# Second attention: one group of ten value rounds, and twenty places for exponentials, eight of them in another tensor's memory

## The chip, the cores and the metric

The kernel runs on one core of one Trainium2 chip. The metric is the device time of one execution in microseconds; the time before is the median of three runs.

## The reference, cut to what matters

Two batches of 1024 tokens with 256 features go through four parts, each followed by a residual sum and a layer norm: a differential attention, a gated feed-forward part with a Hadamard transform, a second attention, and a mixture of experts. The change touches the second attention alone:

```python
q = split_heads(x @ Wq + bq)        # 16 heads of 16 features
k = split_heads(x @ Wk + bk)
v = split_heads(x @ Wv + bv)
attn = jnp.einsum('bhqd,bhkd->bhqk', q, k) / jnp.sqrt(jnp.float32(HEAD_DIM))
attn = attn + alibi
attn = jnp.where(causal, attn, jnp.finfo(jnp.float32).min)
p = jax.nn.softmax(attn, axis=-1)
out = jnp.einsum('bhqk,bhkd->bhqd', p, v)
...
return out @ Wo + bo
```

## The kernel before, in words

Each engine has its own list of instructions, written out by hand, and semaphores between the lists. Nothing reorders a list: an instruction that waits holds up all behind it on its engine.

The 16 heads of the second attention are handled as eight pairs for each batch b. `slot1(p)` gives the order of the work in the slot of pair p as tokens, a letter and a number, and TensorE, ScalarE and VectorE each walk through the same tokens and do their own part of each. One slot holds the work of two or three pairs at once:

- `a0` to `a17` are scores of the next pair, queries on the partitions. TensorE makes them (`score_piece`, L1186) in three banks in turn, and VectorE takes the largest of each row (`row_max`, L2087 with the causal mask, L2091 without). A piece `aj` may start when VectorE is done with `a(j-3)`.
- `m0`, `m1`: VectorE puts the largest values of half the rows together (`max_cols`, L2100, L2103, L2105). `n0`, `n1`: TensorE turns these (`max_rows`, L1204), and ScalarE copies them into the rows of the stacked queries QS (L1613), so that the next scores come out with the largest already taken off.
- `t0` to `t17` are turned scores of this pair, keys on the partitions. TensorE makes them (`score_piece_t`, L1224, in the last pair with a masking product ahead of it, L1220) in three other banks; ScalarE takes the exponential into a place of PT (`weights1`, L1621); GpSimd zeroes the future in pieces on the diagonal (`cut_future`, L2421), but for the last pair.
- `v` and `w` are value products (`weigh_values`, L1246): four products run side by side in four column strips of the array, 32 columns each, and such a round is issued ten times for a pair, into one bank. `v_rounds` says which, `ROUNDS_V` cuts them into groups. Each product is issued as two matmuls, so a group of three rounds is 24 of them in the profile. `v` is of this pair, `w` the last group of the pair before.
- `c0`: ScalarE copies the finished bank out (L1632). `o0`: TensorE turns the copy (L1259), and VectorE divides by the sums (L2115, L2122).

Before pair 0, a list of its own (`FIRST1`) makes the projections (U), the values (V), all the a, m and n of pair 0 and its t0 to t3. Slot 0 holds no w, c or o; the last pair's slot (7) no a, m or n; and what is called slot 8 holds the last group, c and o.

PT has 12 places of 512 columns and a pair makes 18 pieces, so an exponential waits until the group that last reads its place is done (`pt_free`).

The order of a slot:

```python
order = """a0 a1 a2 t0 t1 t2 a3 w3 c0 a4 t3 t4 a5 t5 a6 a7 t6 o0 a8 t7 a9 a10 t8 t9 v0 a11 m0 t10 a12
           a13 v1 t11 t12 a14 t13 a15 t14 n0 a16 a17 t15 v2 m1 t16 t17 n1""".split()
```

Of the kernel before, what the change touches and what calls it, by code (L numbers as in the profile page):

```python
# [24 lines left out]
F32 = mybir.dt.float32  # L25
# [4 lines left out]
ACT = mybir.ActivationFunctionType  # L30
# [3 lines left out]
P = 128  # L34
B, T, HID = 2, 1024, 256
NT = T // P
KC = HID // P
HALF = 512
# [26 lines left out]
PIECES1, TURNED1, FIRST_HALF = 18, 18, 5  # L65
RING1 = 3
PT_COLS = 12 * 512
A_FREE = 1024
ROUNDS_V = (2, 2, 3, 3)
GROUPS_V = len(ROUNDS_V)  # L70
MAX_ROW = 0
SHIFT1 = 96.0
MAX_COLS = SLOT1 + 2
SCALE1 = float(D1 ** -0.5)
# [20 lines left out]
def build(nc, d):  # L95
    with ExitStack() as ctx:
        program(nc, d, ctx)


def program(nc, d, ctx):  # L100
    def sem(name):
        return ctx.enter_context(nc.semaphore(name))

    def sb(name, shape, dt=F32, scope=ctx):
        return scope.enter_context(nc.sbuf_tensor(name, shape, dt))
# [6 lines left out]


    X = sb("X", [P, NT, ROW])
    XT_h = sb("XT_h", [P, KC, T], F32R)
    XT_l = sb("XT_l", [P, KC, T], F32R)
    ident_r = sb("ident_r", [P, P], F32R)
# [95 lines left out]
    Vs = sb("Vs", [P, NT, HEADS1, 32], F32, s)  # L213
# [28 lines left out]
    with ExitStack() as s:  # L242
        QK_h = sb("QK_h", [P, 4, T], F32R, s)
        QK_l = sb("QK_l", [P, 4, T], F32R, s)
        PT = sb("PT", [P, PT_COLS], F32, s)
# [152 lines left out]
    t_used = sem("t_used")  # L398
# [19 lines left out]
    def tile(i, n=P):  # L418
        return slice(i * n, (i + 1) * n)
# [61 lines left out]
    def bank1(i):  # L481

        return ps[i // 2][:, tile(i % 2, HALF)]

    def slot1(p):

        order = """a0 a1 a2 t0 t1 t2 a3 w3 c0 a4 t3 t4 a5 t5 a6 a7 t6 o0 a8 t7 a9 a10 t8 t9 v0 a11 m0 t10 a12  # L490
                   a13 v1 t11 t12 a14 t13 a15 t14 n0 a16 a17 t15 v2 m1 t16 t17 n1""".split()
        tokens = [(x.rstrip("0123456789"), int(x.lstrip("abcdefghijklmnopqrstuvwxyz"))) for x in order]
        late = (("w", GROUPS_V - 1), ("c", 0), ("o", 0))
        if p == 0:
            return [t for t in tokens if t not in late and (t[0] != "t" or t not in FIRST1)]
        if p == PAIRS1 - 1:
            return [t for t in tokens if t[0] not in ("a", "m", "n")]
        return list(late) if p == PAIRS1 else tokens
# [33 lines left out]
    def x_bank(k, j):  # L532

        return ps[X_BANKS[k][j // 2]][:, tile(j % 2, HALF)]
# [46 lines left out]
    for j, piece in enumerate(T_PIECES):  # L581
        at = 0
# [4 lines left out]
    def diagonals(j):  # L587

        starts = itertools.accumulate([z - a for n, kb, a, z in T_PIECES[j]], initial=0)
        return [at // P for at, (n, kb, a, z) in zip(starts, T_PIECES[j]) if a == kb * P]  # L590
# [3 lines left out]
    def v_rounds(c):  # L594


        if c in (0, 3):
            n = 0 if c == 0 else 1
            return [(0, n, 0), *((kb, 1 - n, 3) for kb in range(2)), (1, n, 0), *((kb, 1 - n, 3) for kb in range(2, NT))]
        n = c - 1  # L600
        return [*((kb, n, 1) for kb in range(4)), *((kb, 1 - n, 2) for kb in range(6))]

    def v_group(k):

        first = sum(ROUNDS_V[:k])
        return [(r, c, *v_rounds(c)[r]) for r in range(first, first + ROUNDS_V[k]) for c in range(4)]

    def v_needs(k):
        return {T_AT[n, kb, q][0] for r, c, kb, n, q in v_group(k)}

    V_LAST = [max(k for k in range(GROUPS_V) if j in v_needs(k)) for j in range(TURNED1)]
    PT_SLOTS = PT_COLS // HALF

    def pt_free(p, j):

        g = TURNED1 * p + j - PT_SLOTS
        return None if g < 0 else GROUPS_V * (g // TURNED1) + V_LAST[g % TURNED1]

    def pt_slot(p, j):
        return (TURNED1 * p + j) % PT_SLOTS * HALF  # L620

    def n_level(j):
        return max(2 * (a // HALF) + n + 1 for n, kb, a, z in T_PIECES[j])
# [19 lines left out]
    def _(sp):  # L643
# [89 lines left out]
        def store(b):  # L733
            for q in range(STORES):
                sp.wait_ge(ln_done, LN_B * b + LN_B - NT + (q + 1) * (NT // STORES))
                t = slice(q * (NT // STORES), (q + 1) * (NT // STORES))
                sp.dma_start(d["out"][b].rearrange("(t p) n -> p t n", p=P)[:, t], X[:, t, 0:HID]).then_inc(out_done, 16)

# [21 lines left out]
        for b in range(B):  # L760
# [6 lines left out]
            sp.wait_ge(out_done, 16 * STORES * b + 1)  # L767
            sp.dma_start(X[:, :, 0:HID], d["x"][b].rearrange("(t p) n -> p t n", p=P)).then_inc(xd_in, 16)
            if b == 0:
# [53 lines left out]
    def _(pe):  # L823
# [7 lines left out]
        def transpose_x(b, k, h):  # L831

            for j in (2 * h, 2 * h + 1):
# [6 lines left out]
                for c in range(KC):  # L840
                    for r in range(2):
                        mm = nc.tensor.transpose(x_bank(k, j)[:, c * 2 * P + r * P:c * 2 * P + (r + 1) * P],
                                                 (X if k else Xn)[:, 2 * j + r, tile(c)], ident[:] if b or k else ident_raw[:])
                mm.then_inc(xt_ps, 1)
# [384 lines left out]
        def attn1_pair(b, p):  # L1229
            G = PAIRS1 * b + p  # L1230

            def weigh_values(p, k):

                G = PAIRS1 * b + p
                pe.wait_ge(t_used, TURNED1 * G + max(v_needs(k)) + 1 + RING1)
                if p < PAIRS1 - 1:
                    pe.wait_ge(p_cut, len(CUT) * (G - b) + sum(j <= max(v_needs(k)) for j in CUT))
                if k == 0:
                    pe.wait_ge(ots_done, G + 1)
                if k == 0 and p == 0:  # L1240
                    pe.wait_ge(vb_done, NT * b + NT)
                for r, c, kb, n, q in v_group(k):
                    cut = P if kb == 2 * q + 1 else 0
                    j, off = T_AT[n, kb, q]
                    at = pt_slot(p, j) + off
                    mm = nc.tensor.matmul(bank1(6)[32 * c:32 * c + 32, n * 2 * P + cut:(n + 1) * 2 * P],  # L1246
                                          Vs[:, kb, 2 * p + n, :], PT[:, at + cut:at + 2 * P], start=r == 0, stop=True,
                                          skip_group_check=True, tile_position=(0, 32 * c))
                mm.then_inc(pv1_done, 1)

            def output(G):

                pe.wait_ge(ots_done, G + 2)
                if p < PAIRS1:
                    pe.wait_ge(n_done, 4 * G + 8)
                else:
                    pe.wait_ge(o1_done, G)
                for blk in range(4):
                    mm = nc.tensor.transpose(bank1(7)[:, tile(blk)], OTs[:, tile(blk)], ident[:])  # L1259
                mm.then_inc(o_ps, 1)  # L1260

            for kind, n in slot1(p):
                if kind == "a":
                    score_piece(b, p + 1, n)
                elif kind == "t":
                    score_piece_t(b, p, n)
                elif kind == "n":
                    max_rows(b, p + 1, n)
                elif kind == "v":
                    weigh_values(p, n)  # L1270
                elif kind == "w":
                    weigh_values(p - 1, n)
                elif kind == "o":
                    output(G - 1)
# [84 lines left out]
    def _(act):  # L1359
# [254 lines left out]

        def weights1(b, p, n):

            free, at = pt_free(p, n), pt_slot(p, n)
            if free is not None:
                act.wait_ge(pv1_done, GROUPS_V * PAIRS1 * b + free + 1)
            act.wait_ge(t_ready, TURNED1 * (PAIRS1 * b + p) + n + 1)  # L1620
            nc.scalar.activation(PT[:, at:at + HALF], bank1(RING1 + n % RING1), ACT.Exp, scale=SCALE1).then_inc(t_used, 1)  # L1621

        def attn1_pair(b, p):
            G = PAIRS1 * b + p
# [83 lines left out]
    def _(dve):  # L1708
# [8 lines left out]
        def residual(b, k, t, y):  # L1717
            return nc.vector.tensor_tensor(X[:, t, 0:HID], y, X[:, t, 0:HID], ALU.add)

        def stats(b, k, n, order=tuple(range(NT))):  # L1720
            dve.wait_ge(z_done, LN_B * b + NT * k + n + 1)
            t = order[n]
            nc.vector.bn_stats(st[:, t, :], X[:, t, 0:HID]).then_inc(ln_st, 1)

# [7 lines left out]
        def layernorm(b, k, h):  # L1732
# [5 lines left out]
            for t in range(4 * h, 4 * h + 4):  # L1738
                nc.vector.tensor_scalar(X[:, t, 0:HID], X[:, t, 0:HID], mv[:, t, 0:1], rstd[:, t:t + 1], ALU.subtract,
                                        ALU.mult).then_inc(ln_done, 1)  # L1740
# [571 lines left out]
    def _(pool):  # L2312
# [102 lines left out]
        def cut_future(G, p, j):  # L2415

            blocks = diagonals(j)
            at = pt_slot(p, j)
            part = PT[:, at:at + HALF].rearrange("p (k c) -> p k c", c=P)[:, blocks[0]:blocks[-1] + 1:max(1, blocks[-1])]
            pool.wait_ge(t_used, TURNED1 * G + j + 1 + RING1)  # L2420
            nc.gpsimd.affine_select(part, part, pattern=[[0, len(blocks)], [1, P]], compare_op=ALU.is_ge, fill=0.0, base=0,  # L2421
                                    channel_multiplier=-1).then_inc(p_cut, 1)
# [171 lines left out]
```

## Time and profile before

| what | value |
|---|---|
| median of three runs | 1553.92 us (1553.0 to 1554.9) |
| the profiled execution | 1554.1 us, its span 1552.4 us |
| TensorE busy (matmuls) | 1488.6 us, 96% |
| VectorE busy | 1048.7 us, 68% |
| ScalarE busy | 946.9 us, 61% |
| GpSimd busy | 745.5 us, 48% |
| mean granted TensorE clock | 0.997 |

The busy times are sums over the whole span, and the stages differ. The second attention takes place twice, once for each batch, from about 496 to 647 us and from about 1258 to 1409 us.

### The profile page before, as it was taken

How to read it: one execution, taken by the hardware profiler on the slowest of the kernel's cores; microseconds unless marked ns; L12 is line 12 of the kernel's file. 1: busy time of each engine (PE TensorE's matmuls, PEld its weight loads, DVE VectorE, ACT ScalarE, POOL GpSimd, SP SyncE). 2: the span in 40 equal slices, each digit the busy share in tenths (PEclk: the TensorE clock that was granted, in tenths of full speed). 3: DMA queues.
4: the chain of work that ended last, by engine and by line, in shares of the span. 5: the costliest groups of instructions: out<-in, count | busy, mean ns of one | idle time of the engine just before them, and what ended most of it. 6: DMA issues, size and time to landing. Idle time of an engine off the chain costs nothing.

```text
span 1552.4 us, 30896 instructions
## 1 busy us (share of the span) xinstructions
PE 1488.6 (96%) x10366; PEld 1288.6 (83%) x10366; DVE 1048.7 (68%) x2838; ACT 946.9 (61%) x2060; POOL 745.5 (48%) x785
## 2 busy tenths in 40 slices
PE   8999999999999999899999999999999999999996
PEld 7889989899888677688988899998988876667885
DVE  6667666676736888474676876766766478875656
ACT  5767666675644677553667666666664457775453
POOL 3757647575460222443546375654765322234541
PEclk9999999999999999999999999999999999999998
DMA  4110000102110422134320200000022123313143
GB/s 140 35 69 5 15 28 3 41 5 93 52 64 13 83 49 55 32 114 137 107 85 15 82 5 15 30 14 27 5 94 71 43 50 63 54 33 138 56 137 113
DMA packets 48198, 88.03 MB, mean 57 GB/s; under 512 B 9601, under 2 KB 30481, under 8 KB 46929
## 3 DMA queue, kind: packets, MB, share of 16 engines
q1 hardware_dynamic: 43552, 75.28, 16.8%
q0 software_dynamic: 3744, 10.26, 1.9%
q8 instruction: 75, 1.23, 0.3%
q10 hardware_dynamic: 768, 0.79, 0.2%
q14 instruction: 59, 0.48, 0.1%
HBM read 60.18 MB, written 19.76 MB: 51 GB/s over the span
## 4 chain that ended last, share of the span: by engine, by line
PE 78%; DVE 10%; ACT 4%; issue 4%; POOL 2%; DMA 1%; SPq 0%; ACTq 0%; DVEq 0%; POOLq 0%
PE ps L414 20%; PE ps L416 19%; PE ps L415 19%; PE ps L1246 5%; PE ps L1224 4%; PE ps L952 4%; PE ps L1186 3%; PE ps L878 2%; ACT PT L1621 1%; DVE E L1842 1%; DVE PT_l L1826 1%; POOL xs L2499 1%; DVE masked L2087 1%; DVE nmax_part L2091 1%; DVE X L1982 1%
## 5 line engine op out<-in xcount | busy, mean ns | idle before, releaser
L1459 ACT ACTIVATE E<-E,nmax 128x128 f32<-128x128 f32 (+7 forms) x256 | 198.9, 777 | 122.6 <-DVE nmax L1842 120.4
L2361 POOL TENSOR_SCALAR E<-E,mixc 128x128 f32<-128x128 f32 (+7 forms) x128 | 95.8, 748 | 230.3 <-DVE mixc L1820 229.9
L1621 ACT ACTIVATE PT<-ps 128x512 f32<-128x512 f32 x288 | 155.1, 601 | 61.2 <-PE ps L1224 60.1
L414 PE MATMUL ps<-V_h,PT_h 128*128 128x256 f32 x576 | 165.1, 287 | 4.0 <-DVE O L1831 4.0
L416 PE MATMUL ps<-V_h,PT_l 128*128 128x256 f32 x576 | 162.8, 283 | 0.0
L415 PE MATMUL ps<-V_l,PT_h 128*128 128x256 f32 x576 | 162.6, 282 | 0.0
L1842 DVE CUSTOM_DVE_ANT_1 E<-ps,causal 128x768 f32<-128x768 f32 (+3 forms) x128 | 130.6, 1020 | 33.0 <-PE ps L416 31.7
L414 PE MATMUL ps<-K_h,Q_h 128*128 128x512 f32 (+3 forms) x384 | 141.0, 367 | 1.4 <-DVE Q_l L1764 1.2
L2421 POOL TENSOR_SCALAR_AFFINE_SELECT PT<-PT 128x256 f32<-128x256 f32 (+1 forms) x140 | 49.9, 361 | 179.0 <-ACT PT L1621 177.8
L416 PE MATMUL ps<-K_h,Q_l 128*128 128x512 f32 (+3 forms) x384 | 133.0, 346 | 0.0
L415 PE MATMUL ps<-K_l,Q_h 128*128 128x512 f32 (+3 forms) x384 | 132.8, 346 | 0.0
L2087 DVE CUSTOM_DVE_ANT_0 masked<-ps,causal 128x128 bf16<-128x128 f32 (+3 forms) x256 | 110.3, 487 | 32.7 <-PE ps L1186 32.5
L1826 DVE TENSOR_TENSOR PT_l<-ps,PT_h 128x128 fp32r<-128x128 f32 (+7 forms) x128 | 96.8, 756 | 38.9 <-ACT PT_h L1439 38.1
L1186 PE MATMUL ps<-KS,QS 128*128 128x512 f32 (+3 forms) x384 | 114.6, 374 | 2.9 <-DVE nmax L2087 1.5
L414 PEld LDWEIGHTS ps<-V_h,PT_h 128*128 128x128 f32 x576 | 109.3, 190 | 6.4 <-issue 2.9
L2364 POOL TENSOR_TENSOR E<-E,E 128x384 f32<-128x384 f32 (+3 forms) x80 | 108.5, 1356 | 6.7
L415 PEld LDWEIGHTS ps<-V_l,PT_h 128*128 128x128 f32 x576 | 109.4, 190 | 1.2
L416 PEld LDWEIGHTS ps<-V_h,PT_l 128*128 128x128 f32 x576 | 109.3, 190 | 0.0
L1224 PE MATMUL ps<-QS,KS 128*128 128x512 f32 (+3 forms) x384 | 108.0, 359 | 0.4 <-ACT QS L1613 0.4
L414 PE MATMUL ps<-XT_h,Fw_h 128*128 128x512 f32 x256 | 102.5, 400 | 3.2 <-DVE rank L2197 1.9
L416 PE MATMUL ps<-XT_h,Fw_l 128*128 128x512 f32 x256 | 101.0, 395 | 0.0
L1526 ACT CAST H_h<-Hf 128x512 fp32r<-128x512 f32 x64 | 39.8, 621 | 99.9 <-DVE Hf L1927 98.7
(271 smaller groups left out, 4694.1 us busy)
## 6 DMA issues: line engine op xcount, KB each, us to landing
Wa_raw<-in_wa SPq DMA_DIRECT2D x8, 1024.0 KB, 4.9
Fw_raw<-in_fa SPq DMA_DIRECT2D x32, 256.0 KB, 2.7
E_raw<-in_fe SPq DMA_DIRECT2D x8, 768.0 KB, 7.6
xs<-in_xs SPq DMA_DIRECT2D x2, 2967.0 KB, 12.6
Wa_raw<-in_wo SPq DMA_DIRECT2D x8, 512.0 KB, 3.5
yg<-ys SPq DMA_DIRECT2D x8, 512.0 KB, 5.9
xg<-xs SPq DMA_DIRECT2D x6, 645.0 KB, 8.2
KS<-QK_h SPq DMA_DIRECT2D x56, 64.0 KB
```

The lines of the kernel that those rows point to most:

```text
L414: nc.tensor.matmul(out, a_h, b_h, start=start, stop=False, **kw)
L415: nc.tensor.matmul(out, a_h, b_l, start=False, stop=False, **kw)
L416: return nc.tensor.matmul(out, a_l, b_h, start=False, stop=stop, **kw)
L1186: mm = nc.tensor.matmul(bank1(j % RING1)[:, at:at + z - a], QS[:, 2 * (p % Q_PAIRS) + n, tile(i)], KS[:, p % K_PAIRS, a:z], start=at == 0, ...
L1224: mm = nc.tensor.matmul(bank[:, at:at + z - a], KS[:, p % K_PAIRS, tile(kb)], QS[:, 2 * (p % Q_PAIRS) + n, a:z], start=not diagonal and k ...
L1459: nc.scalar.activation(e[:, 0:w], e[:, 0:w], ACT.Exp, scale=-1.0, bias=nmax[:, s % 4, m:m + 1], accum_out=lsum[:, s % 4, m:m + 1]).then_in ...
L1621: nc.scalar.activation(PT[:, at:at + HALF], bank1(RING1 + n % RING1), ACT.Exp, scale=SCALE1).then_inc(t_used, 1)
L1826: nc.vector.tensor_tensor(PT_l[n % 2][:, 0:w], pt_bank(n, last)[:, 0:w], PT_h[n % 2][:, 0:w].bitcast(F32), ALU.subtract).then_inc(pt_lo, 1)
L1842: nc.vector.tensor_tensor_reduce(out=negated, in0=scores, in1=added, scale=-1.0, scalar=3e38, op0=ALU.add, op1=ALU.min, accum_out=nmax[:, ...
L2087: ins = nc.vector.tensor_tensor_reduce(out=masked[:, j % RING1, cols], in0=scores, in1=causal[:, CAUSAL - (z - a):], scale=-1.0, scalar=3e ...
L2361: nc.gpsimd.tensor_scalar(e2, e2, mixc[:, n % 4:n % 4 + 1], 1.0, ALU.mult, ALU.mult).then_inc(mix_scaled, 1)
L2364: nc.gpsimd.tensor_tensor(e1, e1, e2, ALU.add).then_inc(p_ready, 1)
```

## The change

`ROUNDS_V` becomes one group of ten rounds. All of a pair's value products are then `w0`, in the next pair's slot, and there are no v tokens. The exponentials have 20 places: the 12 of PT and 8 of `PT_more`, a tensor that lies in the memory of `XT_h` and `XT_l` (the transposed x, whose last readers in this stage are the projections and values of `FIRST1`). In the order, t2 moves behind `c0`, because its place is freed by `w0`.

```diff
-ROUNDS_V = (2, 2, 3, 3)
+ROUNDS_V = (10,)
 GROUPS_V = len(ROUNDS_V)
...
     X = sb("X", [P, NT, ROW])
+    with ExitStack() as r:
+        PT_more = sb("PT_more", [P, 2 * KC * T], F32, r)
     XT_h = sb("XT_h", [P, KC, T], F32R)
     XT_l = sb("XT_l", [P, KC, T], F32R)
...
-        order = """a0 a1 a2 t0 t1 t2 a3 w3 c0 a4 t3 t4 a5 t5 a6 a7 t6 o0 a8 t7 a9 a10 t8 t9 v0 a11 m0 t10 a12
-                   a13 v1 t11 t12 a14 t13 a15 t14 n0 a16 a17 t15 v2 m1 t16 t17 n1""".split()
+        order = """a0 a1 a2 t0 t1 a3 w0 c0 t2 a4 t3 t4 a5 t5 a6 a7 t6 o0 a8 t7 a9 a10 t8 t9 a11 m0 t10 a12 a13 t11
+                   t12 a14 t13 a15 t14 n0 a16 a17 t15 m1 t16 t17 n1""".split()
...
-    PT_SLOTS = PT_COLS // HALF
+    PT_OWN, XT_SLOTS = PT_COLS // HALF, KC * T // HALF
+    PT_SLOTS = PT_OWN + 2 * XT_SLOTS
...
-    def pt_slot(p, j):
-        return (TURNED1 * p + j) % PT_SLOTS * HALF
+    def pt_piece(p, j, a=0, z=HALF):
+
+        slot = (TURNED1 * p + j) % PT_SLOTS
+        if slot < PT_OWN:
+            return PT[:, slot * HALF + a:slot * HALF + z]
+        slot -= PT_OWN
+        return PT_more[:, slot * HALF + a:slot * HALF + z]
```

The value products, the exponentials and the cuts then take their operand from `pt_piece`. Lines behind the change move by 7 or 8: L1246 is L1253 in the changed kernel, L1186 is L1194, L1204 is L1212 and L1224 is L1232.

The first place is the beginning of a slot on TensorE (pair 2's): the pieces t0 and t1 (QS, KS: 128x512 x2), t2 (128x128 and 128x384), a3 (KS, QS: 128x512), the group (PT, Vs) and a4. Before:

```order
L1224 MATMUL ps<-QS,KS 128x512 [waits t_used,n_done] x2
L1224 MATMUL ps<-QS,KS 128x128 [waits t_used]
L1224 MATMUL ps<-QS,KS 128x384
L1186 MATMUL ps<-KS,QS 128x512 [waits a_used]
L1246 MATMUL ps<-PT,Vs 32x256 [waits p_cut,t_used]
L1246 MATMUL ps<-PT,Vs 32x256 x7
L1246 MATMUL ps<-PT,Vs 32x128 x4
L1186 MATMUL ps<-KS,QS 128x512 [waits a_used]
```

And with the change, from t0 to a4, without the inner rows of the group:

```order
L1232 MATMUL ps<-QS,KS 128x512 [waits t_used,n_done] x2
L1194 MATMUL ps<-KS,QS 128x512 [waits a_used]
L1253 MATMUL ps<-PT_more,Vs 32x256 [waits ots_done,p_cut,t_used]
L1253 MATMUL ps<-PT_more,Vs 32x256 x3
L1253 MATMUL ps<-PT,Vs 32x256 x8
L1253 MATMUL ps<-PT,Vs 32x128 x4
...
L1253 MATMUL ps<-PT_more,Vs 32x128 x4
L1232 MATMUL ps<-QS,KS 128x128 [waits t_used]
L1232 MATMUL ps<-QS,KS 128x384
L1194 MATMUL ps<-KS,QS 128x512 [waits a_used]
```

The group of 12 products has become one of 40, t2 stands behind it, and a4 behind both.

The second place is the end of that slot on TensorE: a16 and a17 (128x512 x2), t15, the group v2, t16, t17 and the transposes of n1 (nmax_cols). Before:

```order
L1186 MATMUL ps<-KS,QS 128x512 [waits a_used] x2
L1224 MATMUL ps<-QS,KS 128x128 [waits t_used]
L1224 MATMUL ps<-QS,KS 128x384
L1246 MATMUL ps<-PT,Vs 32x256 [waits p_cut,t_used]
L1246 MATMUL ps<-PT,Vs 32x256 x11
L1224 MATMUL ps<-QS,KS 128x128 [waits t_used]
L1224 MATMUL ps<-QS,KS 128x384
L1224 MATMUL ps<-QS,KS 128x256 [waits t_used]
L1224 MATMUL ps<-QS,KS 128x256
L1204 MATMUL ps<-ident_r,nmax_cols 66x128 [waits nm_lo,n_done]
```

And with the change:

```order
L1194 MATMUL ps<-KS,QS 128x512 [waits a_used] x2
L1232 MATMUL ps<-QS,KS 128x128 [waits t_used]
L1232 MATMUL ps<-QS,KS 128x384
L1232 MATMUL ps<-QS,KS 128x128 [waits t_used]
L1232 MATMUL ps<-QS,KS 128x384
L1232 MATMUL ps<-QS,KS 128x256 [waits t_used]
L1232 MATMUL ps<-QS,KS 128x256
L1212 MATMUL ps<-ident_r,nmax_cols 66x128 [waits nm_lo,n_done]
```

The twelve products between t15 and t16 are gone from there, as are the eight of v0 ahead of a11 and the eight of v1 behind a13. The list of VectorE and those of the DMA queues have not changed.

## Rows read from the trace of the kernel before

**Rows 1.** The page's busy time of each engine, share of the span and instructions.
```profile
PE 1488.6 (96%) x10366; PEld 1288.6 (83%) x10366; DVE 1048.7 (68%) x2838; ACT 946.9 (61%) x2060; POOL 745.5 (48%) x785
```
**Rows 2.** Table by stretch: length, busy time of PE, PEld, DVE, ACT, POOL (instructions), clock, DMA.
```profile
600.46:616.34 15.88, 15.65 (x142) 11.17 (x141) 13.20 (x49) 12.21 (x24) 4.13 (x11) 1.00 0.31 75
```
**Rows 3.** TensorE in order of time, slot of pair 5 into 6: start, length, what, [idle before].
```profile
600.46 1.29 PE L1246 MATMUL ps<-PT,Vs 128*32 128x256 f32 x24
601.67 0.50 PE L1186 MATMUL ps<-KS,QS 128*128 128x512 f32 x1
602.01 0.68 PE L1224 MATMUL ps<-QS,KS 128*128 128x128 f32 x3
602.53 0.40 PE L1186 MATMUL ps<-KS,QS 128*128 128x512 f32 x1
602.76 0.39 PE L1224 MATMUL ps<-QS,KS 128*128 128x512 f32 x1
...
605.79 1.07 PE L1246 MATMUL ps<-PT,Vs 128*32 128x256 f32 x16
606.80 0.50 PE L1186 MATMUL ps<-KS,QS 128*128 128x512 f32 x1
...
611.94 1.50 PE L1246 MATMUL ps<-PT,Vs 128*32 128x256 f32 x24 [0.23 <-POOL PT L2421]
613.37 0.79 PE L1224 MATMUL ps<-QS,KS 128*128 128x128 f32 x4
614.00 0.60 PE L1204 MATMUL ps<-ident_r,nmax_cols 128*66 128x128 f32 x4
...
616.01 0.40 PE L1186 MATMUL ps<-KS,QS 128*128 128x512 f32 x1
616.34 1.29 PE L1246 MATMUL ps<-PT,Vs 128*32 128x256 f32 x24
```
**Rows 4.** VectorE in order of time, the same slot.
```profile
602.32 0.69 DVE L2087 CUSTOM_DVE_ANT_0 masked<-ps,causal 128x512 bf16<-128x512 f32 x1 [0.39 <-PE ps L1186]
...
609.94 0.29 DVE L2087 CUSTOM_DVE_ANT_0 masked<-ps,causal 128x128 bf16<-128x128 f32 x1 [0.35 <-PE ps L1186]
...
613.09 0.17 DVE L2105 SCALAR_TENSOR_TENSOR nmax_cols<-nmax,nmax_cols 128x8 fp32r<-128x8 f32 x1
615.04 0.29 DVE L2087 CUSTOM_DVE_ANT_0 masked<-ps,causal 128x128 bf16<-128x128 f32 x1 [1.77 <-PE ps L1186]
...
618.20 0.69 DVE L2087 CUSTOM_DVE_ANT_0 masked<-ps,causal 128x512 bf16<-128x512 f32 x1 [0.40 <-PE ps L1186]
```
**Rows 5.** TensorE, then VectorE, in order of time, pair 0's slot.
```profile
519.35 0.63 PE L1204 MATMUL ps<-ident_r,nmax_cols 128*66 128x128 f32 x4 [0.67 <-DVE nmax_cols L2105]
...
521.25 0.50 PE L1186 MATMUL ps<-KS,QS 128*128 128x512 f32 x1 [0.46 <-DVE nmax L2087]
...
519.12 0.17 DVE L2105 SCALAR_TENSOR_TENSOR nmax_cols<-nmax,nmax_cols 128x8 fp32r<-128x8 f32 x1
520.41 0.29 DVE L2087 CUSTOM_DVE_ANT_0 masked<-ps,causal 128x128 bf16<-128x128 f32 x1 [1.12 <-PE ps L1186]
...
523.10 0.69 DVE L2087 CUSTOM_DVE_ANT_0 masked<-ps,causal 128x512 bf16<-128x512 f32 x1
```
**Rows 6.** TensorE at the ends of slots 0, 6 and 7; ScalarE, three exponentials in a row.
```profile
534.67 0.60 PE L1204 MATMUL ps<-ident_r,nmax_cols 128*66 128x128 f32 x4
...
629.88 0.60 PE L1204 MATMUL ps<-ident_r,nmax_cols 128*66 128x128 f32 x4
...
631.64 1.29 PE L1246 MATMUL ps<-PT,Vs 128*32 128x256 f32 x24
...
645.11 1.29 PE L1246 MATMUL ps<-PT,Vs 128*32 128x256 f32 x24 [0.88 <-ACT PT L1621]
...
616.18 1.58 ACT L1621 ACTIVATE PT<-ps 128x512 f32<-128x512 f32 x3
```
**Rows 7.** Table by stretch, from the end of the first list into pair 0's slot.
```profile
517.80:526.50 8.70, 7.18 (x29) 4.03 (x28) 7.48 (x28) 3.63 (x7) 0.41 (x1) 1.00 0.58 97
```

More of the change, by code:

```diff
@@ L1244, in weigh_values @@
                     j, off = T_AT[n, kb, q]
-                    at = pt_slot(p, j) + off
                     mm = nc.tensor.matmul(bank1(6)[32 * c:32 * c + 32, n * 2 * P + cut:(n + 1) * 2 * P],
-                                          Vs[:, kb, 2 * p + n, :], PT[:, at + cut:at + 2 * P], start=r == 0, stop=True,
+                                          Vs[:, kb, 2 * p + n, :], pt_piece(p, j, off + cut, off + 2 * P), start=r == 0, stop=True,
                                           skip_group_check=True, tile_position=(0, 32 * c))
@@ L1615, in weights1 @@
         def weights1(b, p, n):
-            free, at = pt_free(p, n), pt_slot(p, n)
+            free = pt_free(p, n)
             if free is not None:
@@ L1620, in weights1 @@
             act.wait_ge(t_ready, TURNED1 * (PAIRS1 * b + p) + n + 1)
-            nc.scalar.activation(PT[:, at:at + HALF], bank1(RING1 + n % RING1), ACT.Exp, scale=SCALE1).then_inc(t_used, 1)
+            nc.scalar.activation(pt_piece(p, n), bank1(RING1 + n % RING1), ACT.Exp, scale=SCALE1).then_inc(t_used, 1)
         def attn1_pair(b, p):
@@ L2417, in cut_future @@
             blocks = diagonals(j)
-            at = pt_slot(p, j)
-            part = PT[:, at:at + HALF].rearrange("p (k c) -> p k c", c=P)[:, blocks[0]:blocks[-1] + 1:max(1, blocks[-1])]
+            part = pt_piece(p, j).rearrange("p (k c) -> p k c", c=P)[:, blocks[0]:blocks[-1] + 1:max(1, blocks[-1])]
             pool.wait_ge(t_used, TURNED1 * G + j + 1 + RING1)
```

## The prediction

> **What bounds the kernel now.** I read the page's busy times first, then the stage that the change touches. TensorE is busy 96% of the span [rows 1], which says that it is the bound on average and nothing of this stage. So the second view is a table by stretch, for one slot of the second attention (from one group w3 to the next, 15.88 us): TensorE 15.65 us busy, VectorE 13.20, ScalarE 12.21 [rows 2]. TensorE is full here as well, but VectorE has only 2.7 us to spare, and the order of the tokens is fixed, so what matters is when those 2.7 us are asked for.
>
> The third view is TensorE's order of time in that slot [rows 3]. The reader is to see four visits to the value products, 1.21 us (w3, two whole rounds and a half one: 600.46 to 601.67), 1.01 (v0, two whole rounds), 1.43 (v2, three) and, as w3 less one whole round, 0.78 (v1). A whole round is 1.43 less 1.01, some 0.43 us; a half one (128 columns) some 0.21. So ten rounds, eight whole and two half, are 3.86, and each visit holds some 0.15 that is no round. Around a visit the neighbours are slower too: a product of 512 columns steps in 0.23 (602.53 to 602.76), but the one ahead of a visit takes 0.33 (616.01 to 616.34) and the one behind it 0.34 (601.67 to 602.01). One visit thus costs 0.15 + 0.10 + 0.11 = 0.36 us of edges.
>
> The fourth view is VectorE's order of time in the same slot [rows 4]. It starts piece a4 at 602.32, ends m1 at 613.26 (613.09 and 0.17), and is idle for 0.35 us of that: the chain from a4 to the end of m1 is 10.6 us of VectorE's own work. It idles 1.77 us from m1 to the next a0, and 0.40 before a4, because TensorE is at w3 then. The last view is the slot of pair 0, where no group of values runs until v0 [rows 5]: there TensorE waits for VectorE, 0.67 us before n1 (for the last step of m1) and 0.46 before a3 (for a bank that VectorE holds). Without value products in between, TensorE is ahead of VectorE. So the stage is balanced: the value products are now the filler while VectorE works.
>
> **The change part by part.** Edges: of four visits in each pair three go, 3 x 0.36 = 1.08 us of TensorE's work. That is a gain only where TensorE is what the others wait for; the rest of the sum asks whether it still is.
>
> The places for exponentials, 8 of them in the transposed x's memory: nothing reads or writes that memory from the last products V7 until after the attention, and the exponentials lose waits rather than gain any. I cost them at nothing. The wait of t2 onward for w0 is new: ScalarE stands at c0 until all ten rounds are done, with t2 to t17 behind it. From w0's end it has one copy, 16 exponentials and the two casts of n0. Three exponentials take 1.58 us in a row [rows 6], so 0.49 each and 0.60 for one alone. Taking all 19 instructions as alike, that is 9.3 us in a row, and 11.4 if each stood alone, less than the 11.5 us that VectorE needs from the same moment (below). Covered, by 0.1 to 2.2 us. POOL's cuts follow the exponentials and are covered with them; the DMA queues only wait for exponentials, and get more time.
>
> The order is what costs. One slot of the new order, from the end of m1 (time 0):
> - n1 starts at 0.06 (519.35 against 519.29, [rows 5]).
> - n1 to w3 is 2.34 us now (614.00 to 616.34), with t2 in it; t2 has the shape of t3, 0.29 (602.01 to 602.53 is t3 and one product of 0.23). Without t2: 2.05. But a3 needs the bank of a0: VectorE starts a0 1.12 after m1's end, and a3 starts 0.84 after that (520.41 to 521.25, [rows 5]), so at 1.96, and w0 0.33 behind it: 2.29.
> - w0 is 3.86 + 0.15 = 4.01: over at 6.30.
> - t2 with the edge is 0.40: a4 starts at 6.70 and reaches VectorE 0.55 later (0.40 for the product, and the 0.15 that lie between 601.67 + 0.50 and 602.32): 7.25.
> - VectorE's chain from a4 to m1: 10.6, so 17.85.
>
> VectorE has done a0 to a3 by 3.9 (618.20 less 0.40, counted from its a0 at 615.04, is 2.76 us, and a0 is at 1.12), so it stands idle for 3.35 us where it now stands 0.40. The slot becomes 17.85 against 15.88: **+1.97 us**. TensorE's gain of 1.08 does not show: with 14.6 us of work left it idles 3.3 us of the slot, before n1 and in short waits for banks.
>
> The sum for one of the two batches:
> - Pair 0: no value product at all. VectorE is the bound: a4 starts at 523.10 [rows 5], and the chain without an output (10.6 - 0.7) ends at 533.1, so n1 starts at 533.15 instead of 534.67 [rows 6], and w0 another 0.1 earlier: **-1.6**.
> - The five slots from the group of pair 1's slot to that of pair 6's: 5 x 1.97 = **+9.85**.
> - The sixth, into the last pair's slot: there are no pieces a, so n1 to the group is 1.76 us now (629.88 to 631.64, [rows 6]) and some 1.35 without t2 and its mask: 17.85 - 2.29 + 0.06 + 1.35 = 16.97 against 15.30 (616.34 to 631.64): **+1.67**.
> - The last pair's slot: 13.47 us now (631.64 to 645.11), with stalls for exponentials. New: w0 4.01; t2, 0.40 with the edge and some 0.4 for its mask and its end; then 16 exponentials at 0.49 and 0.2 to the group behind, 12.8: **-0.65**.
> - The end: all ten rounds stand alone behind the last exponential instead of three: 4.01 - 1.21 = **+2.8**.
>
> Together +12.1, and for both batches, which run the same order, +24.2 us. The profiled execution took 1554.1 us (span 1552.4), 0.2 above the median of 1553.92, so I add to the median: 1578.
>
> **Bounds of the unknown terms.** The length of a group of ten rounds is in no row. From below it is the rounds alone, 3.86; from above four visits end to end, 1.21 + 1.01 + 0.78 + 1.43 = 4.43. I take 4.01, nearest to w3's own form. That is -0.15 to +0.4 us in each of 14 groups: -2 to +6. VectorE's chain of 10.6 us holds some short waits that may go, 0.3 in each of 12 slots: -4. A piece that arrives late costs as much again: +4.
>
> **The rivals.**
> A, the edges decide, and the kernel is faster. The mechanism: TensorE stays the bound, since VectorE catches up with the pieces that it gets late. For it: TensorE is 98% busy in the slot [rows 2]. Price: -1.08 in six slots, with the first, seventh and last terms as above (-1.6, -0.65, +2.8): -5.9 in a batch, -12 in all, so 1542. The Trainium skill says that a change of the tiling mode drains TensorE ("TensorEngine Tiling (Array Packing)", Tiling Modes, Key Properties), and that the engine with the highest occupancy is to be improved first ("Perfetto Trace Analysis", Identifying the Most-Contended Engine); by both the change is a gain, and the 0.36 us of edges agree with the first. Against A: it decides only where VectorE gets from a4 to m1 within 15.88 - 1.08 - 7.25 = 7.55 us, and the rows show 10.6. The waits in pair 0's slot show the same from the other side.
>
> B, the clock. TensorE now waits in every slot, and if the granted clock fell to the lower of its two levels (1.2 of 2.4 GHz) there, products would take twice as long. Of TensorE's 15.65 us some 8.5 lie behind the group and would become 17, so the slot 6.30 + 17 = 23.3, another 5.5 us in each of 12: near 1645. Against it: where TensorE waited in the same way, 7.18 of 8.70 us busy from 517.8 on, the granted clock was 1.00 [rows 7]; new slots would be about 83% busy too. The Trainium skill warns of idle gaps between bursts of matmuls for this reason ("TensorE: Matmul & The Clock Gate", Why this matters for your kernels).
>
> C, the filler goes but VectorE's idle time is smaller than worked out, since 2.7 us of idle time a slot are there already. Then VectorE's own work of 13.2 with the 1.12 before a0 alone would make the slot 14.3, and TensorE's 14.8 the bound: that is A again. With half of the 3.35 us saved the slot is 16.2, and the kernel near 1558. Against it: the order is fixed, a4 stands behind w0 on TensorE, and VectorE has nothing else in its list.
>
> **How the numbers follow.** The forecast, 1578, gets 0.88; A 0.05, B 0.03, C 0.04. The forecast's own bounds, +24.2 with -6 to +10, are 1572 to 1588; I open the lower end to 1570 for part of C. About 0.2% (3 us) is what a measurement of this kernel can tell from no change. A is faster, 0.05; C is split between same (0.02) and slower; the rest is slower: 0.93.
>
> **What would show it.** Right: in the table by stretch a slot between groups of 17.5 to 18.2 us with VectorE still near 13.2 busy; one row of 80 value products in 4.0 us; an idle time of 3 us or more in VectorE before a4, released by TensorE; TensorE's wait of over 1 us before the transposes n1, released by VectorE's m1; ScalarE's copy waiting some 3 us for the value products. Wrong: slots under 16.5, or the same wait before n1 released by ScalarE or POOL; a granted clock under 1.00 in the stage.

## The result, and the profile after

The changed kernel took 1586.08 us (median of eight runs, 1582.58 to 1588.3) against 1553.81 for the kernel before: a ratio of 1.0205, 95% interval 1.0194 to 1.0216. That is 32.3 us slower, inside the range given and 8 us above the number. The profiled execution took 1583.78 us, its span 1582.0, which is 29.6 more than the span of before; the terms below are of that one.

The table by stretch, for one slot from group to group, then for the slot behind it, and for 4.1 us around the end of that one. The columns are those of [rows 2].

```profile
588.56:606.61 18.05, 16.07 (x141) 11.00 (x140) 13.24 (x49) 12.31 (x24) 4.27 (x11) 1.00 0.27 47
```
```profile
606.61:625.75 19.14, 17.16 (x142) 12.01 (x141) 14.01 (x53) 12.54 (x25) 4.20 (x12) 0.92 0.21 53
622.30:626.40 4.10, 4.03 (x21) 2.99 (x25) 2.59 (x13) 2.24 (x4) 1.06 (x3) 0.58 0.02 4
```

The slot is 18.05 us instead of 15.88 [rows 2], with VectorE as busy as before (13.24 against 13.20). TensorE's busy time reads 16.07 us in it, more than before (15.65) and not the 14.6 of the forecast, so it is idle for 1.98 us and not for 3.3. The saved edges do not show in this column. Busy time also depends on how the products are spaced: with the same instructions, e2_half_max below reads 14.98. The second slot is longer by 1.1, and its granted clock is 0.92; in the 4.1 us around its end it is 0.58, so TensorE spent most of them at the lower of its two levels.

TensorE in order of time, the end of the first of these slots and the start of the next, then the end of that one:

```profile
604.31 0.60 PE L1212 MATMUL ps<-ident_r,nmax_cols 128*66 128x128 f32 x4 [1.56 <-DVE nmax_cols L2112]
604.66 1.06 PE L1194 MATMUL ps<-KS,QS 128*128 128x128 f32 x6
...
606.61 1.07 PE L1253 MATMUL ps<-PT_more,Vs 128*32 128x256 f32 x16
...
610.64 0.55 PE L1232 MATMUL ps<-QS,KS 128*128 128x128 f32 x2
611.03 0.40 PE L1194 MATMUL ps<-KS,QS 128*128 128x512 f32 x1
...
615.44 0.50 PE L1194 MATMUL ps<-KS,QS 128*128 128x512 f32 x1 [0.31 <-DVE nmax_part L2098]
...
622.37 0.67 PE L1212 MATMUL ps<-ident_r,nmax_cols 128*66 128x128 f32 x4 [1.57 <-DVE nmax_cols L2112]
622.73 1.81 PE L1194 MATMUL ps<-KS,QS 128*128 128x128 f32 x6
```

The reader is to see three things. The group is one visit, 606.61 to 610.64, 4.03 us. TensorE waits 1.56 us before n1 for VectorE's last step of m1, where it had no wait before [rows 3], and 0.31 for a bank. And the six products of a0 to a2, 1.06 us behind the first wait, take 1.81 behind the second.

VectorE in the slot of the first row, at its two waits (a4 and a0), and ScalarE's copy c0 in the slot behind it:

```profile
593.52 0.69 DVE L2094 CUSTOM_DVE_ANT_0 masked<-ps,causal 128x512 bf16<-128x512 f32 x1 [3.45 <-PE ps L1194]
...
605.35 0.29 DVE L2094 CUSTOM_DVE_ANT_0 masked<-ps,causal 128x128 bf16<-128x128 f32 x1 [1.19 <-PE ps L1194]
```
```profile
610.78 0.59 ACT L1639 COPY Wv_raw<-ps 128x512 f32<-128x512 f32 x1 [3.54 <-PE ps L1253]
```

VectorE now idles 3.45 us before a4 (0.40 before, [rows 4]) and 1.19 before a0 (1.77 before). Between these two it has no idle time that the timeline lists: its chain is what the slot waits for. The page's chain of waits points the same way for the whole span, where VectorE's share has gone from 10% (first line, before) to 18% (second line, after):

```profile
PE 78%; DVE 10%; ACT 4%; issue 4%; POOL 2%; DMA 1%; SPq 0%; ACTq 0%; DVEq 0%; POOLq 0%
```
```profile
PE 71%; DVE 18%; ACT 4%; issue 3%; POOL 1%; DMA 1%; SPq 0%; ACTq 0%; DVEq 0%; POOLq 0%
```

### The profile page after: what moved, and what is told of

Same layout as the page of the kernel before. It is cut to its first block, busy times and chain, and to the rows that moved or that the text cites. A ratio compares the mean times of both kernels' runs of the same rounds, so it can differ in the third digit from the quotient of the medians.

```text
span 1582.0 us, 30838 instructions
## 1 busy us (share of the span) xinstructions
PE 1496.2 (95%) x10366; PEld 1290.2 (82%) x10366; DVE 1049.0 (66%) x2838; ACT 947.8 (60%) x2060; POOL 745.9 (47%) x785
## 3 DMA queue, kind: packets, MB, share of 16 engines
q1 hardware_dynamic: 43552, 75.28, 16.4%
## 4 chain that ended last, share of the span: by engine, by line
PE 71%; DVE 18%; ACT 4%; issue 3%; POOL 1%; DMA 1%; SPq 0%; ACTq 0%; DVEq 0%; POOLq 0%
PE ps L416 19%; PE ps L418 19%; PE ps L417 19%; DVE nmax_part L2098 5%; PE ps L1253 4%; DVE masked L2094 4%; PE ps L960 4%; PE ps L886 2%; DVE E L1849 1%; PE ps L1194 1%; DVE PT_l L1833 1%; POOL xs L2505 1%; PE ps L1232 1%; DVE X L1989 1%; PE ps L850 1%
## 5 line engine op out<-in xcount | busy, mean ns | idle before, releaser
L1194 PE MATMUL ps<-KS,QS 128*128 128x512 f32 (+3 forms) x384 | 124.6, 393 | 7.8 <-DVE nmax_part L2098 3.8
L1232 PE MATMUL ps<-QS,KS 128*128 128x512 f32 (+3 forms) x384 | 108.1, 359 | 0.9 <-ACT PT L1628 0.4
L1628 ACT ACTIVATE PT<-ps 128x512 f32<-128x512 f32 x176 | 95.1, 600 | 19.8 <-PE ps L1232 19.0
L1194 PEld LDWEIGHTS ps<-KS,QS 128*128 128x128 f32 x384 | 67.1, 193 | 48.6 <-DVE nmax_part L2098 29.5
L417 PE MATMUL ps<-XT_l,Fw_h 128*128 128x512 f32 x256 | 100.5, 393 | 0.0
```

What stands on the lines that cost most here:

```text
L417: nc.tensor.matmul(out, a_h, b_l, start=False, stop=False, **kw)
L1194: mm = nc.tensor.matmul(bank1(j % RING1)[:, at:at + z - a], QS[:, 2 * (p % Q_PAIRS) + n, tile(i)], KS[:, p % K_PAIRS, a:z], start=at == 0, ...
L1232: mm = nc.tensor.matmul(bank[:, at:at + z - a], KS[:, p % K_PAIRS, tile(kb)], QS[:, 2 * (p % Q_PAIRS) + n, a:z], start=not diagonal and k ...
L1628: nc.scalar.activation(pt_piece(p, n), bank1(RING1 + n % RING1), ACT.Exp, scale=SCALE1).then_inc(t_used, 1)
```

## The experiments

My theory was the forecast's: VectorE has nothing to do while TensorE is in a long group, and the fixed order gives that time back nowhere. The rivals: the twenty places, ScalarE held at c0, the lower clock, and the number of visits with their edges. All medians below stand beside runs of the kernel before on the same chip (medians of 1554.5 to 1555.0); the change itself stands beside 1553.81.

**The places alone (e1_places).** The changed kernel with the groups and the order of before:

```diff
-ROUNDS_V = (10,)
+ROUNDS_V = (2, 2, 3, 3)
...
-        order = """a0 a1 a2 t0 t1 a3 w0 c0 t2 a4 t3 t4 a5 t5 a6 a7 t6 o0 a8 t7 a9 a10 t8 t9 a11 m0 t10 a12 a13 t11
-                   t12 a14 t13 a15 t14 n0 a16 a17 t15 m1 t16 t17 n1""".split()
+        order = """a0 a1 a2 t0 t1 t2 a3 w3 c0 a4 t3 t4 a5 t5 a6 a7 t6 o0 a8 t7 a9 a10 t8
+                   t9 v0 a11 m0 t10 a12 a13 v1 t11 t12 a14 t13 a15 t14 n0 a16 a17 t15 v2 m1 t16 t17 n1""".split()
```

> The twenty places alone: four groups and the order of the kernel before, with eight places in the transposed x's memory. My theory (VectorE starved behind the long group) expects the time of the kernel before, 1554 within 3 us, and slots of 15.9 us: exponentials only lose waits. A rival that blames the places (their memory, or exponentials that now run at another time) expects a good part of the 32 us lost, 1565 or more.

Measured: 1554.67 us, ratio 1.0001 (0.9992 to 1.0010). The places cost nothing, and alone they bring nothing.

**VectorE's chain shortened (e2_half_max).**

```diff
-                    ins = nc.vector.tensor_reduce(dst, scores, AX.X, ALU.max, negate=True)
+                    ins = nc.vector.tensor_reduce(dst, scores[:, 0:HALF // 2], AX.X, ALU.max, negate=True)
```

> The changed kernel with VectorE's eight plain reductions of a pair over 256 of their 512 columns: the row maxima of one half of those columns are left out, so VectorE's chain from a4 to m1 is shorter by 8 x some 0.27 = 2.1 us (a reduction steps in 0.60; a piece of 256 columns in 0.345). My theory expects every slot shorter by just that, 18.05 to about 15.9 us, and the list ahead of pair 0 and pair 0's slot too: 8 x 2.1 in each batch, near 1552. A rival in which ScalarE, held at c0 until the group is done with t2 to t17 behind it, sets the slot expects slots of 18 us still and under 5 us gained, from the list ahead of pair 0. A rival in which TensorE's work sets it expects the same as that.

Measured: 1555.41 us. The table by stretch and VectorE's two waits in that slot:

```profile
580.72:596.88 16.16, 14.98 (x142) 11.16 (x141) 11.04 (x49) 12.13 (x24) 4.27 (x11) 1.00 0.30 52
```
```profile
585.68 0.69 DVE L2094 CUSTOM_DVE_ANT_0 masked<-ps,causal 128x512 bf16<-128x512 f32 x1 [3.46 <-PE ps L1194]
...
595.62 0.29 DVE L2094 CUSTOM_DVE_ANT_0 masked<-ps,causal 128x128 bf16<-128x128 f32 x1 [1.19 <-PE ps L1194]
```

VectorE's busy time falls by 2.20 us (13.24 to 11.04) and the slot by 1.89 (18.05 to 16.16), while both waits stay, 3.46 and 1.19. ScalarE's and TensorE's instructions are the same, so neither sets the slot. I had 15.9 and 1552; of the 0.3 us missing in a slot, 0.16 is a new wait of VectorE for o0, and no row here places the rest.

**TensorE kept busy ahead of n1 (e3_keep_clock).**

```diff
-                if p == 0:
-                    keep_clock(bank1(7), 6)
+                keep_clock(bank1(7), 6)
```

> The changed kernel, and TensorE computes six products of 512 columns into the bank of n1 before it waits there, in every slot as it does already for pair 0; 6 x 0.23 = 1.4 us of the 1.57 us that it waits there anyway. If the lower clock after that wait is the part of the loss that my sum lacks, the granted clock is 1.00 in every slot, no slot is over 18.2 us, and the time is 1578 to 1582, 4 to 8 us less than the change. If the clock costs nothing that counts, it stays at 1586 within 2 us. If the products lengthen the wait, it is slower than the change.

Measured: 1581.29 us, all five runs between 1581.17 and 1581.81. TensorE's order of time at one n1, and the two slots in the table by stretch that answer to those of the changed kernel:

```profile
603.38 1.66 PE L836 MATMUL ps<-ident_r 128*128 128x512 f32 x6
604.99 0.63 PE L1211 MATMUL ps<-ident_r,nmax_cols 128*66 128x128 f32 x4
```
```profile
589.32:607.31 17.99, 17.57 (x147) 12.03 (x147) 13.24 (x49) 12.28 (x24) 4.28 (x11) 1.00 0.28 48
607.31:625.29 17.98, 17.55 (x147) 12.02 (x146) 13.24 (x49) 12.29 (x24) 4.18 (x11) 1.00 0.22 57
```

The idle time before n1 is filled, the granted clock is 1.00 in both, all ten whole slots of the two batches are 17.97 to 17.99 us, and the median is 4.8 us below the change (5.9 when each is taken against its own runs of before: 26.3 us slower here, 32.3 for the change). This also takes away the change's scatter of 5.7 us between runs. Not all of the gain is the clock: TensorE starts n1 0.06 us after m1's end here (604.93 to 604.99) and 0.15 after it in the change, and the slots are 17.98 us where the change's undisturbed ones are 18.05, some 0.9 us in the kernel. So the lower clock is some 4 to 5 us of the loss at the median, a part that my sum lacked, and 26 us of the loss are not the clock.

**Two groups (e4_seven_three).**

```diff
-ROUNDS_V = (10,)
+ROUNDS_V = (7, 3)
...
-        order = """a0 a1 a2 t0 t1 a3 w0 c0 t2 a4 t3 t4 a5 t5 a6 a7 t6 o0 a8 t7 a9 a10 t8 t9 a11 m0 t10 a12 a13 t11
-                   t12 a14 t13 a15 t14 n0 a16 a17 t15 m1 t16 t17 n1""".split()
+        order = """a0 a1 a2 t0 t1 t2 a3 w1 c0 a4 t3 t4 a5 t5 a6 a7 t6 o0 a8 t7 a9 a10
+                   t8 t9 a11 m0 t10 a12 a13 t11 t12 a14 t13 a15 t14 n0 a16 a17 t15 m1 t16 t17 v0 n1""".split()
```

> Twenty places and two groups: seven rounds of this pair right before n1, where TensorE waits 1.57 us for VectorE, and the last three behind a3 as in the kernel before, with t2 ahead of them again. My theory: the wait of VectorE before a4 is 0.4 again instead of 3.45; the seven rounds with their edges (3.2 us) fill the 1.57 us before n1 and put 1.6 us more before a0. The slot is 18.05 - 3.05 + 1.6 = 16.4 us, and with 12 slots and the shorter end (three rounds alone, 2.8 us less in a batch) the kernel takes 1558 to 1566. A rival in which the number of visits sets the time (two instead of one) expects more than 1586.

Measured: 1556.35 us, ratio 1.0010 (1.0001 to 1.0020). One slot, and VectorE's waits in it:

```profile
585.02:601.35 16.33, 15.91 (x142) 10.99 (x141) 13.24 (x49) 12.32 (x24) 4.23 (x11) 1.00 0.29 52
```
```profile
600.05 0.29 DVE L2094 CUSTOM_DVE_ANT_0 masked<-ps,causal 128x128 bf16<-128x128 f32 x1 [2.52 <-PE ps L1194]
...
603.21 0.69 DVE L2094 CUSTOM_DVE_ANT_0 masked<-ps,causal 128x512 bf16<-128x512 f32 x1 [0.40 <-PE ps L1194]
```

The slot came out as worked out (16.33, I had 16.4): 3.05 us less before a4, 1.33 more before a0. The time is 1.7 us better than my range. I take that for the clock: v0 stands where TensorE waited before n1, and the whole slots of the first batch are all 16.32 or 16.33 us. That is argued; no run separates it. With one visit more than the change it is 30 us faster, so the number of visits is not what counts.

**t2 ahead of a3 (e7_t2_ahead).**

```diff
-        order = """a0 a1 a2 t0 t1 a3 w0 c0 t2 a4 t3 t4 a5 t5 a6 a7 t6 o0 a8 t7 a9 a10 t8 t9 a11 m0 t10 a12 a13 t11
-                   t12 a14 t13 a15 t14 n0 a16 a17 t15 m1 t16 t17 n1""".split()
+        order = """a0 a1 a2 t0 t1 t2 a3 w0 c0 a4 t3 t4 a5 t5 a6 a7 t6 o0 a8 t7 a9
+                   a10 t8 t9 a11 m0 t10 a12 a13 t11 t12 a14 t13 a15 t14 n0 a16 a17 t15 m1 t16 t17 n1""".split()
```

> The changed kernel with t2's product ahead of a3 again, so that a4 is the first thing behind the group; its exponential still waits for c0. My theory: a4 comes 0.29 us earlier after the group, and the group as much later less the 0.15 that a3 waited, so the slot is 17.8 to 17.9 instead of 18.05 and the kernel 1581 to 1585. If what ScalarE does behind c0 set the slot, t2's exponential could start at once behind the copy, and the slot would be 0.4 us or more shorter, under 1580.

Measured: 1582.80 us, undisturbed slots of 17.80 us. ScalarE has t2's scores long before c0 there, and 0.25 us a slot is gained: the upper end of my sum (0.15 to 0.25), and short of the 0.4 or more that a hold at c0 would give back. So the hold is covered, as the forecast had it; the stronger evidence is e2_half_max.

**v2 later in the kernel before (e6_v2_late).**

```diff
-        order = """a0 a1 a2 t0 t1 t2 a3 w3 c0 a4 t3 t4 a5 t5 a6 a7 t6 o0 a8 t7 a9 a10 t8 t9 v0 a11 m0 t10 a12
-                   a13 v1 t11 t12 a14 t13 a15 t14 n0 a16 a17 t15 v2 m1 t16 t17 n1""".split()
+        order = """a0 a1 a2 t0 t1 t2 a3 w3 c0 a4 t3 t4 a5 t5 a6 a7 t6 o0 a8 t7 a9 a10 t8
+                   t9 v0 a11 m0 t10 a12 a13 v1 t11 t12 a14 t13 a15 t14 n0 a16 a17 t15 m1 t16 t17 v2 n1""".split()
```

> The kernel before, twelve places, with v2 moved behind t17, right before n1, and nothing else. My theory: TensorE's wait of 0.23 us for the cut before v2 goes, and the slot is 15.4 to 15.7, so 1548 to 1552. If twelve places make exponentials wait for the later v2, the slot grows and the kernel is slower than 1554.

Measured: 1550.15 us, ratio 0.9976 (0.9966 to 0.9987), faster by a little. Its slot is 15.50 us, with TensorE busy for all of it:

```profile
583.08:598.58 15.50, 15.50 (x142) 11.00 (x141) 13.19 (x49) 12.17 (x24) 4.23 (x11) 1.00 0.33 57
```

**Groups where TensorE would wait (e5_four_20, e8_three, e9_four_12).** The changed kernel with four groups again, e5:

```diff
-ROUNDS_V = (10,)
+ROUNDS_V = (2, 2, 3, 3)
...
-        order = """a0 a1 a2 t0 t1 a3 w0 c0 t2 a4 t3 t4 a5 t5 a6 a7 t6 o0 a8 t7 a9 a10 t8 t9 a11 m0 t10 a12 a13 t11
-                   t12 a14 t13 a15 t14 n0 a16 a17 t15 m1 t16 t17 n1""".split()
+        order = """a0 a1 a2 t0 t1 t2 a3 w3 c0 a4 t3 t4 a5 t5 a6 a7 t6 o0 a8 t7 a9 v0 a10
+                   t8 t9 a11 m0 t10 a12 a13 t11 t12 v1 a14 t13 a15 t14 n0 a16 a17 t15 m1 t16 t17 v2 n1""".split()
```

e9 is the kernel before, with its twelve places, in that same order. The changed kernel with three groups, e8:

```diff
-ROUNDS_V = (10,)
+ROUNDS_V = (2, 4, 4)
...
-        order = """a0 a1 a2 t0 t1 a3 w0 c0 t2 a4 t3 t4 a5 t5 a6 a7 t6 o0 a8 t7 a9 a10 t8 t9 a11 m0 t10 a12 a13 t11
-                   t12 a14 t13 a15 t14 n0 a16 a17 t15 m1 t16 t17 n1""".split()
+        order = """a0 a1 a2 t0 t1 t2 a3 w2 c0 a4 t3 t4 a5 t5 a6 a7 t6 o0 a8 t7 a9 v0
+                   a10 t8 t9 a11 m0 t10 a12 a13 t11 t12 a14 t13 a15 t14 n0 a16 a17 t15 m1 t16 t17 v1 n1""".split()
```

> Twenty places and four groups (2, 2, 3, 3), placed where TensorE would wait for VectorE: v0 behind a9, v1 behind t12, v2 right before n1, w3 behind a3 as before. My theory: no group is longer than VectorE's waiting pieces cover, and TensorE neither waits 0.23 us for a cut before v2 nor before n1. The slot is TensorE's own 15.65 us or a little less, 15.3 to 15.7, and the kernel 1545 to 1551, faster than both. If the positions do not matter as long as the groups are short, it takes 1554 like the kernel before.

> Twenty places and three groups (2, 4, 4): v0 behind a9, v1 right before n1, w2 behind a3. One visit less than in the kernel before, 0.36 us, but the group of four behind a3 leaves VectorE idle 0.4 us longer, and n1 comes later by the fourth round of v1. My theory: 15.4 to 15.7 us a slot, 1547 to 1553; a longer group gives back what the edge saves, so not faster than the one with four groups in the same places. If the edges were what counts, it is 4 us faster than that one.

> The kernel before, twelve places, with the order of the version that beat both (v0 behind a9, v1 behind t12, v2 right before n1). It tells what the twenty places are worth in that version. My theory: the positions give most of it, TensorE being the bound in a slot; the places only free the last pair's slot of waits for exponentials, 1 to 2 us in a batch. 1546 to 1549. If the places were what paid, it stays at 1550 or more.

Measured: e5 1544.80 us, ratio 0.9935 (0.9921 to 0.9948); e8 1544.95, 0.9936 (0.9922 to 0.9949); e9 1547.65, 0.9958 (0.9944 to 0.9971). All three beat both kernels; e5 is 10.1 us faster than the kernel before. One slot of e5, and VectorE's waits in it:

```profile
582.24:597.59 15.35, 15.35 (x141) 10.88 (x140) 13.20 (x49) 12.27 (x24) 4.23 (x11) 1.00 0.31 54
```
```profile
584.10 0.69 DVE L2094 CUSTOM_DVE_ANT_0 masked<-ps,causal 128x512 bf16<-128x512 f32 x1 [0.40 <-PE ps L1194]
```

TensorE never waits in that slot. e8 has one visit less and a slot of 15.44 us, 0.09 more, so the edge that it saves does not show; that the longer groups give it back is how I read it, and no run separates the two. I had e5 at 1545 to 1551 and e8 at 1547 to 1553, and both came out a little under. e9 shows what the twenty places are worth once the groups are well placed: some 3 us (2.9 between the medians, 3.3 when each is taken against its own runs of before). Its whole slots are those of e5 (15.35 against 15.36 us). The difference lies in the last pair's slot, 15.2 us in e5 and 16.8 in e9 from the group to the turning of the attention's output (642.82 and 644.76): with twelve places TensorE waits there for an exponential ahead of the last group:

```profile
641.23 1.29 PE L1246 MATMUL ps<-PT,Vs 128*32 128x256 f32 x24 [1.21 <-ACT PT L1621]
```

## Why the prediction was right, and where its size was off

The direction and its cause held: TensorE's edges were saved (one visit, 4.03 us against 4.01 forecast), and the slot is set by VectorE, which stands idle behind the long group and then has its whole chain to do. By its terms, for the first batch, from the group starts on TensorE (534.40, 552.45, 570.50, 588.56, 606.61, 625.75, 642.90 and 656.00 us):

| term | forecast | measured |
|---|---|---|
| pair 0, n1 to the first group | -1.6 | -1.58 (16.06 against 17.64) |
| five slots | +9.85 | +12.0 (91.35 against 79.35) |
| the sixth slot | +1.67 | +1.85 (17.15 against 15.30) |
| the last pair's slot | -0.65 | -0.37 (13.10 against 13.47) |
| the end | +2.8 | +2.81 |
| together | +12.1 | +14.7 |

The second batch measures +14.7 too. The mis-sized term is the five slots, for two reasons. (Pair 0's term came closer than its working deserved: its own addends, 523.10 and 9.9, give 533.0 and not 533.1, so the sum should have been -1.7.)

First, the slot is 18.05, not 17.85. m1's end to n1 is 0.15 us instead of 0.06 (read in pair 0's slot, where products of no use stand ahead of n1; e3_keep_clock, which has them in every slot, gives 0.06 again), n1 to the group 2.30 instead of 2.23, the group 0.02 longer, and VectorE's chain 10.64 (593.52 to 604.16) instead of 10.6. In that chain the steps of m1 with two operands are slower than before, 0.34 and 0.25 us where they took 0.17, and GpSimd runs three cuts without a pause at that time:

```profile
603.33 0.34 DVE L2107 TENSOR_TENSOR nmax<-nmax_part 128x8 f32<-128x8 f32 x1
...
603.91 0.25 DVE L2112 SCALAR_TENSOR_TENSOR nmax_cols<-nmax,nmax_cols 128x8 fp32r<-128x8 f32 x1
```
```profile
603.24 1.38 POOL L2427 TENSOR_SCALAR_AFFINE_SELECT PT<-PT 128x256 f32<-128x256 f32 x3 [1.36 <-ACT PT L1628]
```

The Trainium skill says that a VectorE instruction with two operands in SBUF contends with a GpSimd instruction that reads SBUF ("SBUF — State Buffer", Who interferes with whom). The rows fit that. In this trace all 14 m1 whose steps start while a cut is running take 0.28 to 0.35 us for the first and 0.25 for the last, and the two m1 of pair 0, with no cut running, take 0.17 for both, as here:

```profile
517.70 0.17 DVE L2107 TENSOR_TENSOR nmax<-nmax_part 128x8 f32<-128x8 f32 x1
...
518.11 0.17 DVE L2112 SCALAR_TENSOR_TENSOR nmax_cols<-nmax,nmax_cols 128x8 fp32r<-128x8 f32 x1
```

In e1_places and e5_four_20, where no cut is running when m1's first step begins, all 16 of them take 0.17. That the slow steps begin under a running cut is thus shown; that the two contend for a way into SBUF is argued, as no run here took the cuts away.

Second, the clock. My rival B priced a lower clock as the second half of every slot and gave it 0.03. What came lies between: behind n1's wait the granted clock fell in some slots and not in others (622.37 against 604.31, after waits of 1.57 and 1.56 us), and most of the next 4 us ran at the lower level. In the profiled execution it fell once in each batch, behind 2 of 14 such waits. Each time its slot is 1.1 us longer (19.14 and 19.15) and the next one 0.2 (17.15 where the other batch's sixth slot has 16.96, and 18.23), for the first products of that group are still slow: some 2.5 us together. In the timed runs it is more: the change's runs go from 1582.58 us at a mean granted clock of 0.995 to 1588.3 at 0.990, and e3_keep_clock gives some 4 to 5 us at the median.

The row with the full clock that the forecast set against B [rows 7] was no proof, as TensorE did not wait there "in the same way". The kernel issues six products of no use ahead of pair 0's n1 (`keep_clock`), and they fill most of that wait:

```profile
517.16 1.52 PE L828 MATMUL ps<-ident_r 128*128 128x512 f32 x6
```

TensorE was idle for 0.67 us behind them, and waits 1.57 us now, in slots that have no such products. I had named a granted clock under 1.00 in the stage as a sign against the forecast; it was one, for its size. The clock belonged into the sum as a term, and e3_keep_clock shows it. The Trainium skill warns of idle gaps between bursts of matmuls ("TensorE: Matmul & The Clock Gate", Why this matters for your kernels). The gaps of its warning are longer than the 1.57 us measured here, and the measurement decides.

Rival A fails by e4_seven_three and e2_half_max. The forecast had set the Trainium skill on its side by TensorE's matmul busy time, but the same section ("Perfetto Trace Analysis", Identifying the Most-Contended Engine) has TensorE's headroom judged by its weight loads and its share of peak, not by matmul busy time. By weight loads TensorE was 70% busy in the slot (11.17 of 15.88 us, [rows 2]) and VectorE 83%. C fails by the 3.45 us, which came in full. The places and ScalarE's hold cost nothing, as forecast (e1_places, e7_t2_ahead).

In numbers: 24.2 forecast, 29.4 between the same marks of the stage in the profiled execution. Of the 5.2 between, some 2.5 are the clock, 2.1 the ten whole slots that are 0.2 longer, and 0.6 the two slots of the last pair. At the median the loss is 32.3, and the clock's part some 4 to 5.

## What to carry to other kernels

Work that only fills is worth most in small pieces, placed where the busy engine would otherwise wait for another: here groups of two to four rounds in the slots where TensorE would wait for VectorE (e5_four_20, e8_three). Before joining such pieces to save their edges, add up what the other engine does in the meantime, and how much is queued for it when the long piece begins; a share of 98% for one engine says nothing of that. If the order opens a new wait on TensorE, price the lower clock behind it for some of the slots, or fill the wait; and before a stretch is taken as proof that a wait is harmless, see what the engine is given to do in it.

## What the runs showed of the hardware that was not expected

After waits of 1.50 to 1.57 us, TensorE's granted clock fell to the lower level in a part of the slots (behind 2 of 14 in the profiled execution; 0.58 as the mean of 4.1 us), and the same program's runs then lie 5.7 us apart; with six products of no use in that wait they lie within 0.64 us. And VectorE's small two-operand steps took up to twice their time (0.34 against 0.17 us) when they began while GpSimd was cutting a piece in SBUF (14 of 14), and stayed at 0.17 when no cut was running as they began.
